# A fused cross-attention and feed-forward layer: the order of roots, scalings and values in the first batch is changed

**Trace summary.** The page is one execution under the profiler, slowest core; times in us unless marked ns, Lnnn a source line. Parts: engine busy times, 40 slices in busy tenths (PEclk is TensorE's granted clock), DMA queues, the critical chain, the costliest instruction groups (busy, mean ns, idle before and its releaser), DMA issues.

```text
span 334.7 us, 7599 instructions
## 1 busy us (share of the span) xinstructions
PE 320.5 (96%) x2857; PEld 294.6 (88%) x2858; DVE 178.5 (53%) x393; ACT 191.8 (57%) x535; POOL 185.8 (56%) x231
## 2 busy tenths in 40 slices
PE   6889769999999999999999999999999999999995
PEld 3666659899899999988999999988999999999995
DVE  2727456668567836647747546647735423333332
ACT  2479657967877423576556513676556415666630
POOL 3559995867577920355565810364557513666550
PEclk9999797999999999999999999999999999999999
DMA  6744445546524311112122311122222403233001
GB/s 150 247 113 110 135 137 149 147 122 168 141 72 128 95 63 63 33 37 90 65 64 66 94 33 65 31 49 79 66 68 75 112 0 89 70 96 95 1 2 64
DMA packets 30676, 29.15 MB, mean 87 GB/s; under 512 B 12976, under 2 KB 19504, under 8 KB 30640
## 3 DMA queue, kind: packets, MB, share of 16 engines
q1 hardware_dynamic: 29136, 28.34, 29.8%
q10 hardware_dynamic: 1504, 0.33, 0.5%
HBM read 26.56 MB, written 2.10 MB: 86 GB/s over the span
## 4 chain that ended last, share of the span: by engine, by line
PE 82%; DVE 6%; ACT 4%; POOL 3%; issue 3%; DMA 1%; SPq 0%; DVEq 0%; POOLq 0%
PE f_ps L491 16%; PE f_ps L492 15%; PE f_ps L493 15%; PE f_ps L509 8%; PE f_ps L510 7%; PE f_ps L511 7%; PE s_ps L458 2%; PE s_ps L437 2%; PE s_ps L446 2%; ACT w_raw L801 2%; PE s_ps L461 2%; PE s_ps L330 2%; PE s_ps L339 2%; DMA xs<-xr_dram 1%; POOL w_lo L933 1%
## 5 line engine op out<-in xcount | busy, mean ns | idle before, releaser
L933 POOL TENSOR_TENSOR w_lo<-w_raw,w_hi 128x512 fp32r<-128x512 f32 x87 | 111.6, 1289 | 34.8 <-DVE w_hi L691 33.3
L491 PE MATMUL f_ps<-xn_hi,w_hi 128*128 128x256 f32 x448 | 129.8, 290 | 0.7 <-DVE tg L665 0.4
L493 PE MATMUL f_ps<-xn_lo,w_hi 128*128 128x256 f32 x448 | 127.4, 284 | 0.0
L492 PE MATMUL f_ps<-xn_hi,w_lo 128*128 128x256 f32 x448 | 127.2, 284 | 0.0
L801 ACT ACTIVATE w_raw<-w_raw,scl 128x128 f32<-128x128 f32 x348 | 107.9, 391 | 0.0
L491 PEld LDWEIGHTS f_ps<-xn_hi,w_hi 128*128 128x128 f32 x448 | 85.7, 191 | 8.6 <-issue 8.6
L492 PEld LDWEIGHTS f_ps<-xn_hi,w_lo 128*128 128x128 f32 x448 | 85.3, 190 | 0.0
L493 PEld LDWEIGHTS f_ps<-xn_lo,w_hi 128*128 128x128 f32 x448 | 84.9, 190 | 0.0
L953 POOL TENSOR_TENSOR h_lo<-h,h_hi 128x256 fp32r<-128x256 f32 x56 | 41.3, 737 | 71.5 <-ACT h_hi L841 69.2
L665 DVE SCALAR_TENSOR_TENSOR tg<-th,f_ps 128x256 f32<-128x256 f32 x56 | 23.5, 420 | 76.0 <-ACT th L832 75.9
L509 PE MATMUL f_ps<-h_hi,w_hi 128*128 128x256 f32 x224 | 64.0, 286 | 0.0
(11 more groups left out here) (129 smaller groups left out, 302.7 us busy)
## 6 DMA issues: line engine op xcount, KB each, us to landing
w_raw<-w_dram SPq DMA_DIRECT2D x87, 256.0 KB, 2.7
xs<-xr_dram SPq DMA_DIRECT2D x8, 256.0 KB, 4.1
out_dram<-xs SPq DMA_DIRECT2D x8, 256.0 KB, 2.3
kt<-kd_dram SPq DMA_DIRECT2D x28, 32.0 KB, 2.6
vp<-vd_dram SPq DMA_DIRECT2D x16, 16.0 KB, 2.4
e<-mask_dram ACTq DMA_DIRECT2D x1, 128.0 KB, 2.6
kt<-kd_dram ACTq DMA_DIRECT2D x4, 32.0 KB, 2.9
scl<-scales_dram SPq DMA_DIRECT2D x1, 84.0 KB, 2.7
```

Source lines behind the costliest of these rows:

```text
L491: pe.matmul(dst, w_hi[:, ring, kind, o, :], xn_hi[:, b % 2, o, :], start=(o == 0), stop=False)
L492: pe.matmul(dst, w_lo[:, ring, kind, o, :], xn_hi[:, b % 2, o, :], start=False, stop=False)
L493: last = pe.matmul(dst, w_hi[:, ring, kind, o, :], xn_lo[:, b % 2, o, :], start=False, stop=(o == OCTS - 1))
L933: pool.tensor_tensor(w_lo[:, slot, kind, :, :], w_raw[:, kind, k % RAW, :, :], w_hi[:, slot, kind, :, :].bitcast(F32), ALU.subtract).then_ ...
```

**Timings so far.**

| what | before |
|---|---|
| median of 3 runs, us | 335.84 (335.57 to 336.48) |
| profiled execution: time, us | 336.5 |
| profiled execution: span, us | 334.7 |
| busy, TensorE / VectorE / ScalarE / GpSimd, us | 320.5 / 178.5 / 191.8 / 185.8 |
| TensorE share of the chain that ended last | 82% |
| a weight load, from issue to landing (median of 87), us | 2.7 |
| busy of TensorE from 56 to 100 us of the span, us | 44.00 of 44.00 |

**Task.**

```python
def block(x, ctx, mask, w1, s1, w3, s3, w2, s2):
    xq = layernorm(x).reshape(b, s, 8, 4, 16)
    xk = xv = ctx.reshape(b, t, 8, 16)
    scores = einsum('bsgrd,btgd->bgrst', xq, xk) / 4 + mask
    x = x + einsum('bgrst,btgd->bsgrd', softmax(scores), xv).reshape(b, s, 512)
    xf = layernorm(x)                      # act_quant divides and multiplies back
    g = xf @ (w1 * s1_of_block).T
    u = xf @ (w3 * s3_of_block).T
    return x + (silu(g) * u) @ (w2 * s2_of_block).T
```

**Modification.** The first batch's maxima over one half are taken in two reductions; its values are weighed in four parts (`half_weigh(j, i)`), each in banks of its own, and TensorE computes the first values before the second shift. ScalarE no longer scales pieces 3 and 4 between the exponents of the two halves. GpSimd computes the roots of the second normalisation after 5 pieces instead of 8, and the roots of batch 1's first normalisation between pieces 8 and 9 instead of in step 0. An early piece signals once, when both halves are there. The warming matmuls are 10 and 4 instead of 8 and 5.

```diff
@@ TensorE
+            def turn_tops(j):
+                pe.wait_ge(top_max, j + 2)
+                pe.transpose(FOURS[j][:, 3, 0:P], tops[:, j, :, :, :]..., ident[:, :]).then_inc(top_turned, 1)
             def half_scores(j):
...
-                pe.wait_ge(top_max, j + 1)
-                pe.transpose(banks[:, 3, 0:P], tops[:, j, :, :, :]..., ident[:, :]).then_inc(top_turned, 1)
+                if j == 0:
+                    pe.wait_ge(top_max, 1)
                 for r in range(4):
+                    if j == 0 and r == 2:
+                        turn_tops(0)
...
             def half_values(j, i):
-                pe.wait_ge(e_done, 2 if j == 0 else 3 + i)
+                pe.wait_ge(e_done, 3 if (j, i) == (1, 0) else 2 * j + 2)
+                if (j, i) == (1, 0):
+                    pe.wait_ge(a_done, 1)
...
             half_scores(0)
+            turn_tops(1)
             half_shift(0)
             half_scores(1)
+            half_values(0, 0)
             half_shift(1)
-            for j in range(2):
-                for i in range(2):
-                    half_values(j, i)
+            half_values(0, 1)
+            half_values(1, 0)
+            half_values(1, 1)
...
-            warm(8)
+            warm(10)
             back(0, 1, 0)
             back(0, 1, 1)
-            warm(5)
+            warm(4)
@@ VectorE
-            def half_weigh(j):
-                dve.wait_ge(v_done, 2 * j + 2)
+            def half_weigh(j, i):
+                dve.wait_ge(v_done, 2 * j + i + 1)
...
             def round_weights(k, kind):
                 c, slot, free = LOADS[k]
                 dve.wait_ge(wd_done[kind], OCTS * (k + 1))
-                if 3 * (k - 1) + kind < EARLY:
-                    dve.wait_ge(w_lo_done[kind], k)
@@ ScalarE
             half_exponent(0, 0)
             half_exponent(0, 1)
-            early(3, 4)
             half_exponent(1, 0)
             half_exponent(1, 1)
-            early(5, 6, 7, 8, 9, 10)
+            early(3, 4, 5, 6, 7, 8, 9)
             high_half(0, 0)
             high_half(0, 1)
-            early(11)
+            early(10, 11)
@@ GpSimd
             def early(m):
...
-                pool.tensor_copy(w_hi[...], w_raw[...]).then_inc(w_hi_done[kind], 1)
-                low(k, kind)
+                link(pool.tensor_copy(hi, w_raw[...]))
+                pool.tensor_tensor(w_lo[...], w_raw[...], hi.bitcast(F32), ALU.subtract).then_inc(w_lo_done[kind], 1)
             def attention(slot):
-                if slot - 1 in TURN:
+                if slot - 1 in TURN and TURN[slot - 1] != (1, 0):
                     roots_of(*TURN[slot - 1])
...
-            for m in range(8):
+            for m in range(5):
                 early(m)
             root_of(2)
             root_of(3)
-            for m in range(8, EARLY):
+            for m in range(5, 9):
+                early(m)
+            roots_of(1, 0)
+            for m in range(9, EARLY):
                 early(m)
             half_add(0)
             half_add(1)
```

More of the change, by code:

```diff
@@ L63 @@
 EARLY = 12
+AHEAD = EARLY // 3
 LATER = CHUNKS - RING
@@ L235, in half_exp, with half_out @@
             return FOURS[j][:, :, i * S:(i + 1) * S], e[:, (2 * j + i) % 3, :, :]
-        def half_out(j):
-            return [s_ps[:, 2 - 2 * j + k, :] for k in range(2)]
+        def half_out(j, i):
+            banks, first = [(s_ps, 2), (s_ps, 0), (s_ps, 2), (f_ps, 0)][2 * j + i]
+            return banks[:, first, 0:S], banks[:, first + 1, 0:S]
         def t_bank(b, which, j):
@@ L243, in t_bank @@
                 return f_ps[:, 2 + j, :]
-            return s_ps[:, 2 + j, :] if which == 0 or b == 0 else s_ps[:, j, :]
+            return s_ps[:, 2 + j, :] if which == 0 else s_ps[:, j, :]
         def tokens(b, j):
@@ L317, in warm @@
                 for _ in range(count):
-                    pe.matmul(s_ps[:, 0, :], zeros[:, 0:P], zeros[:, :], start=True, stop=True)
+                    pe.matmul(s_ps[:, 3, :], zeros[:, 0:P], zeros[:, :], start=True, stop=True)
             def turn(b, which, j):
@@ L360, in token_scores @@
                 last.then_inc(tok_done, 1)
+            def turn_tops(j):
+                pe.wait_ge(top_max, j + 2)
+                pe.transpose(FOURS[j][:, 3, 0:P], tops[:, j, :, :, :].rearrange("p r k z -> p (r k z)"),
+                             ident[:, :]).then_inc(top_turned, 1)
             def half_scores(j):
@@ L366, in half_scores @@
                 at = slice(j * TILE, (j + 1) * TILE)
-                pe.wait_ge(top_max, j + 1)
-                pe.transpose(banks[:, 3, 0:P], tops[:, j, :, :, :].rearrange("p r k z -> p (r k z)"), ident[:, :]).then_inc(top_turned, 1)
+                if j == 0:
+                    pe.wait_ge(top_max, 1)
                 for r in range(4):
+                    if j == 0 and r == 2:
+                        turn_tops(0)
                     if r == 3:
@@ L394, in half_values @@
                     pe.wait_ge(in_v[0], 16 * 4)
-                pe.wait_ge(e_done, 2 if j == 0 else 3 + i)
+                pe.wait_ge(e_done, 3 if (j, i) == (1, 0) else 2 * j + 2)
+                if (j, i) == (1, 0):
+                    pe.wait_ge(a_done, 1)
                 weights = half_exp(j, i)[1]
-                values, sums = [dst[:, i * S:(i + 1) * S] for dst in half_out(j)]
+                values, sums = half_out(j, i)
                 for o in range(2):
@@ L416, in sum_turn_attention @@
             def sum_turn_attention(j):
-                pe.wait_ge(a_done, 2 * j + 2)
                 for o in range(OCTS):
+                    pe.wait_ge(a_done, 2 * j + o // 2 + 1)
                     last = pe.matmul(t_bank(0, 1, j)[:, o * P:(o + 1) * P], att[:, o, j * TILE:(j + 1) * TILE], ident[:, :],
@@ L484, in hidden_half @@
                     pe.wait_ge(a_done, OCTS)
-                pe.wait_ge(w_hi_done[kind], k + 1)
+                if k >= AHEAD:
+                    pe.wait_ge(w_hi_done[kind], k + 1 - AHEAD)
                 pe.wait_ge(w_lo_done[kind], k + 1)
@@ L500, in output_step @@
                     pe.wait_ge(y_taken, 2 * b)
-                pe.wait_ge(w_hi_done[2], k + 1)
+                if k >= AHEAD:
+                    pe.wait_ge(w_hi_done[2], k + 1 - AHEAD)
                 pe.wait_ge(w_lo_done[2], k + 1)
@@ L613, in token_maxima @@
                 dve.wait_ge(tok_done, j + 1)
-                dve.tensor_reduce(tops[:, j, :, 0, :], FOURS[j][:, :, :].rearrange("p r (z t) -> p r z t", t=T), AX.X,
-                                  ALU.max).then_inc(top_max, 1)
-            def half_weigh(j):
-                values, sums = half_out(j)
-                blocks = xn[:, 2 * j:2 * j + 2, :].rearrange("p o s -> p (o s)").rearrange("p (a c) -> p a c", c=32)
-                inverse = x_tok[:, j, :]
-                dve.wait_ge(v_done, 2 * j + 2)
+                for banks in [slice(0, 2), slice(2, 4)] if j == 0 else [slice(0, 4)]:
+                    dve.tensor_reduce(tops[:, j, banks, 0, :], FOURS[j][:, banks, :].rearrange("p r (z t) -> p r z t", t=T), AX.X,
+                                      ALU.max).then_inc(top_max, 1)
+            def half_weigh(j, i):
+                values, sums = half_out(j, i)
+                octs = slice(2 * i, 2 * i + 2)
+                blocks = xn[:, 2 * j + i, :].rearrange("p (a c) -> p a c", c=32)
+                inverse = x_tok[:, j, i * S:(i + 1) * S]
+                over = inv[:, i * TB:(i + 1) * TB, :]
+                dve.wait_ge(v_done, 2 * j + i + 1)
                 link(dve.transpose(blocks, sums.rearrange("p (a c) -> p a c", c=32)))
-                link(dve.reciprocal(inv[:, :, :], blocks.rearrange("p a (w d) -> p a w d", w=2)[:, :, :, 0]))
+                link(dve.reciprocal(over, blocks.rearrange("p a (w d) -> p a w d", w=2)[:, :, :, 0]))
                 link(dve.transpose(inverse.rearrange("p (a w d) -> p a w d", w=2, d=16),
-                                   inv[:, :, :].unsqueeze(3).broadcast_to([P, 2 * TB, 2, 16])))
-                dve.tensor_tensor(att[:, :, j * TILE:(j + 1) * TILE], values.rearrange("p (o t) -> p o t", o=OCTS),
-                                  inverse.rearrange("p (o t) -> p o t", o=OCTS), ALU.mult).then_inc(a_done, 2)
+                                   over.unsqueeze(3).broadcast_to([P, TB, 2, 16])))
+                dve.tensor_tensor(att[:, octs, j * TILE:(j + 1) * TILE], values.rearrange("p (o t) -> p o t", o=2),
+                                  inverse.rearrange("p (o t) -> p o t", o=2), ALU.mult).then_inc(a_done, 1)
             def maxima(q):
@@ L734, in _ @@
             token_maxima(1)
-            half_weigh(0)
-            half_weigh(1)
+            for j in range(2):
+                for i in range(2):
+                    half_weigh(j, i)
             statistics(0, 1, 0)
@@ L805, in round_weights @@
                 act.wait_ge(wd_done[kind], OCTS * (k + 1))
-                if 3 * (k - 1) + kind < EARLY:
-                    act.wait_ge(w_lo_done[kind], k)
```

(10 more changed lines are left out.)

**Effect.** The edit cost 2.6% of the run time.

| what | before | after |
|---|---|---|
| median, us | 335.98 (335.57 to 336.52, 6 runs) | 344.62 (344.11 to 345.93, 6 runs) |
| ratio to before, 95% interval | 1 | 1.0261 (1.0241 to 1.0281) |
| profiled execution, span, us | 334.7 | 342.7 |
| start of step 2 in the trace, us | 50.28 | 58.53 |

A forecast was written before the change was run, and what follows sets the result against it. TensorE bounds the kernel from step 2 on, weight and root waits before; a possible 2.5 us gain at step 0 is outweighed by late loads, step 2 starting 6.3 us late: 342.0 us, 8 in 10 between 337.5 and 344.0.

The forecast's parts named there:

- steps from 2 on are limited by TensorE: From step 2 on TensorE is busy 44.00 of 44.00 us, so the time moves with step 2's start, at 50.28.
- The chain: Waits ahead of step 2: late piece 5 delays piece 12, step 0's tanh, batch 1's roots and piece 15; step 2 6.3 us late.
- the gain ahead of step 0: Before step 0: weighing ends about 1.1 us earlier, GpSimd reaches the roots near 30.4, step 0 could start about 2.5 us earlier.
- the start of the chain: Pieces 3 and 4 scaled near 25.2 instead of 21.8; GpSimd begins piece 3 at 26.5, ends roots 32.3, piece 5 34.2.
- The strongest way to the other side: Ahead of step 2: if pieces 12 and 15 arrive before ScalarE asks, the 2.5 us gain stays, at 333.3 us.

**Why the prediction was right in its direction and short in its size.**

The forecast was 342.0 us, between 337.5 and 344.0; the measured 344.62 lies outside. The forecast argued that steps from 2 on are limited by TensorE, so that only the start of step 2 counts: right, since that start moved by 8.25 us and the span by 8.0.

**The main cause.** GpSimd works through its list in order. The change puts roots ahead of undone weight pieces in two places of it (after the change GpSimd stands 6.93 us for batch 1's statistics), and lets ScalarE scale pieces 3 and 4 later. Each piece that GpSimd works late holds back a load, which holds back ScalarE, which has the tanh of a step behind the piece. With all three orders put back (the first roots behind piece 7, batch 1's roots in step 0, pieces 3 and 4 scaled between the exponents) and the weighing in four parts kept, the kernel took 335.46 us, 0.9981 of before, against 344.62 (1.0261): the orders are the whole loss. It has two parts. With only batch 1's roots put back into step 0 the kernel took 339.05 us. With only the two orders ahead of step 0 put back it took 339.63 us. In the traces the two parts add up. From the start of the first half's exponents to step 2 the kernel before took 30.30 us and the changed one 38.50; with batch 1's roots put back it was 34.85, with the other two orders put back 34.04, with all three 30.42. So 3.65 and 4.46 us make 8.11, and all three together are 8.08. In the times 5.6 and 5.0 us make 10.6 against 9.2; with intervals about 1 us wide to each side, and different clocks of TensorE in step 2, this is no sign of an overlap.

**The chain was the one forecast.** The forecast had it from late piece 5 over piece 12, the tanh of step 0, batch 1's statistics and roots and piece 9 to piece 15 and step 2, and the chain of waits after the change names these in this order. The lateness of step 2 became time nearly one for one, 8.25 us of start and 8.0 of span. With the keys and values moved from ahead of piece 12 to behind piece 14 the kernel took 340.56 us against 344.62, which shows that the queue's order, too, was on the path. The Trainium skill, in "DMA: Bandwidth & Descriptors", section "Rules for kernel authors", advises to issue a load early and to wait on its semaphore late, so that its fixed cost overlaps. The traces agree: the load of piece 12 took 3.0 us from issue to landing before the change, and ScalarE did not wait for it; after the change it took 2.7 us, and ScalarE stood 4.07 us for it.

**The step that failed: the gain ahead of step 0, and with it the start of the chain.** The forecast let the weighing end about 1.1 us earlier and step 0 begin 2.5 us earlier, had pieces 3 and 4 scaled from 25.2 us on, and the first roots done at 32.3. The weighing ended 0.3 us later, step 0 began 1.1 us earlier, the scalings began at 26.18 and the roots were done at 34.08. The chain's start was so mis-sized by 1.8 us, and every later link was late by as much:

| event, us | forecast | trace after |
|---|---|---|
| GpSimd begins piece 3 | 26.5 | 27.51 |
| first roots done | 32.3 | 34.08 |
| piece 5 done | 34.2 | 35.98 |
| piece 12 issued | 39.6 | 41.52 |
| tanh of step 0 | 44.2 | 46.12 |
| batch 1's statistics done | 46.7 | 48.57 |
| piece 9 done | 50.8 | 52.78 |
| step 2 begins | 56.6 | 58.53 |

The first 1.0 us of this comes of TensorE's order. The first values now stand ahead of the second shift and wait for the first exponents, so the second half's exponents begin at 24.36 (the forecast's 25.2 for the scalings asks for about 23.4), and the scalings of pieces 3 and 4 follow at 26.18:

```profile
24.36 1.94 ACT L794 ACTIVATE e<-f_ps 128x1024 f32<-128x1024 f32 x2 [2.39 <-PE f_ps L397]
26.18 8.28 ACT L820 ACTIVATE w_raw<-w_raw,scl 128x128 f32<-128x128 f32 x28
```

and before, with two pieces scaled in the gap:

```profile
24.15 1.91 ACT L775 ACTIVATE e<-f_ps 128x1024 f32<-128x1024 f32 x2
```

This is not the chance of one execution: from the first half's exponents to the second's it took 4.33 us in the traces of all seven kernels with this order, and 4.17 before.

The other 0.8 us is GpSimd's wait for the statistics. From the end of piece 4 to the end of the first roots it took 2.7 us, and the forecast had 2.0: the second root waits 0.44 us for the second statistics, which follow the weighing. The weighing ended at 30.21 instead of 29.90 before: 0.3 us later, not 1.1 earlier. Here are its first operations after the change, by VectorE's timeline:

```profile
23.24 0.45 DVE L644 STREAM_TRANSPOSE xn<-s_ps 128x256 f32<-128x256 f32 x1 [4.86 <-PE s_ps L417]
23.73 0.25 DVE L645 RECIPROCAL inv<-xn 128x16 f32<-128x16 f32 x1
24.02 0.45 DVE L646 STREAM_TRANSPOSE x_tok<-inv 128x256 f32<-128x256 f32 x1
24.50 0.42 DVE L648 TENSOR_TENSOR att<-s_ps,x_tok 128x256 f32<-128x256 f32 x1
```

and the same before, for one half:

```profile
24.20 0.72 DVE L623 STREAM_TRANSPOSE xn<-s_ps 128x512 f32<-128x512 f32 x1 [6.24 <-PE s_ps L404]
24.95 0.35 DVE L624 RECIPROCAL inv<-xn 128x32 f32<-128x32 f32 x1
25.34 0.71 DVE L625 STREAM_TRANSPOSE x_tok<-inv 128x512 f32<-128x512 f32 x1
26.15 0.69 DVE L627 TENSOR_TENSOR att<-s_ps,x_tok 128x512 f32<-128x512 f32 x1
```

Half the elements take 0.45 of 0.72 us, so the four parts together are busy 6.3 us (4 x 1.57) against 4.9 (2 x 2.47), and the one us by which they begin earlier is spent.

**The rest of the miss.** The start of the chain is 1.9 us of the 2.6 by which the time lies above the forecast. Step 2 came 8.25 us late and the median rose 8.64; the profiled span agrees with the first within 0.25 us, so this 0.4 us cannot be told from the scatter between executions. The remaining 0.3 us is the base (335.98 us, where the forecast had 335.84) and rounding.

**Two orders hide each other, which the forecast did not say.** It opened its cost with pieces 3 and 4 being scaled after the exponents, and named the early roots as a gain, though its sum has them ahead of piece 5. The runs show that the two stand in for each other. With only the scaling put back the kernel took 344.80 us, with only the first roots put back 344.78 us, against 344.62 with neither; with both it took 339.63 us. Either one keeps piece 12 from being scaled early: the roots because GpSimd waits for the statistics ahead of piece 5 (4.44 us idle with the scaling alone put back), the scaling because piece 5 then still comes late and the high halves, later by the roots, push pieces 10 and 11 behind them.

**The strongest way to the other side** was that pieces 12 and 15 are there before ScalarE asks, at 333.3 us. ScalarE stood 4.07 us for piece 12 and 6.60 us for piece 15, so it did not come about. Even with all three orders put back and the parts kept, the kernel took 335.46 us against 336.23 of the kernel before beside it, 0.8 us less and not 2.5, and the weighing ended no earlier (30.35 against 29.90).

**What to carry to other kernels.**

An engine that works through its list in order makes everything behind a wait as late as that wait: before moving a step forward in such a list, ask when its input is ready, what stands behind it, and which loads the work behind it lets go. A queue of loads is such a list too, and small loads in front of a large one can cost most of their issue time once the buffers are late (here step 2 began 3.9 us earlier when 5.05 us of small loads were moved back). When two orders were changed, undoing one may show nothing because the other still holds the same piece; undo them together before clearing either.

**What the runs showed of the hardware.**

Small issues are not small for the queue. In the changed kernel eight loads of 16 and 32 KB took it 5.05 us to issue, 0.63 us each, while a 256 KB weight load took 0.33 us (median of 87; piece 12, the first behind the eight, took 0.59).

TensorE's clock fell after gaps. These are stretches of the changed kernel (us, then busy times, then the granted clock after the last parenthesis, as a mean over the stretch; the first stretch is the wait for the gate of step 0, the second step 1, the third the wait for step 1's gate, the fourth step 2):

```profile
41.00:47.00 6.00, 0.13 (x2) 0.00 (x0) 0.48 (x2) 2.69 (x9) 0.72 (x1) 0.81 0.44 139
47.00:52.00 5.00, 4.92 (x24) 4.95 (x25) 3.45 (x8) 1.82 (x7) 2.79 (x8) 0.54 0.01 3
52.00:58.00 6.00, 1.19 (x10) 0.79 (x8) 1.11 (x3) 2.55 (x8) 5.84 (x7) 1.00 0.28 94
58.00:63.00 5.00, 4.47 (x26) 4.03 (x27) 2.08 (x5) 3.85 (x12) 5.00 (x5) 0.66 0.76 215
```

After 5.96 idle us step 1 ran at a mean of 0.54 of full speed, and step 2 after 5.34 idle us at 0.66, of which 0.50 from 59 to 61 us. The fall did not come with the start of the gap: ahead of step 2 TensorE was all but idle from 53.2 us on, and the granted clock was still 1.00 from 53 to 58 us. The Trainium skill, in "TensorE: Matmul & The Clock Gate", section "What's actually happening", tells of a gate with two levels, 1.2 GHz by default and 2.4 GHz once the engine has been busy. The matmuls agree: those of 128x256 start 0.21 us apart at 0.50 and 0.12 us apart at 1.00.

The kernel before had the same dip in step 2. TensorE had stood 2.53 us, worked on transposes for 1.4 us and stood 0.35 us more; the stretches 50 to 52 and 52 to 54 us:

```profile
50.00:52.00 2.00, 1.72 (x9) 1.75 (x10) 0.80 (x3) 2.00 (x7) 2.00 (x4) 0.65 0.59 194
52.00:54.00 2.00, 2.00 (x13) 1.78 (x15) 0.87 (x2) 2.00 (x9) 1.95 (x3) 0.50 0.63 156
```

With all three orders put back and the parts kept, step 2 began at 50.60, 0.3 us later than before, yet the clock was back at full speed at 51.8 us instead of 54.0, and the second group of step 2 began at 53.82 instead of 54.47. That may be where the 0.2% lies by which this kernel (335.46 us) beats the one before; it is not shown, nor was it tried whether the other warming (10 and 4 matmuls for 8 and 5) brings it.
